# Moving the gates, the differences and some schedule slots in a two-layer kernel with Mamba-type mixers

### What does this kernel compute?

```python
def _L0_attn_ref(x, W_z, W_params, conv_w, W_dt, b_dt, A_log, D, W_out):
    z = x @ W_z.T
    params = x @ W_params.T
    dt_unproj = params[..., :r]
    C_proj = params[..., r + n:]
    dt = jax.nn.softplus(dt_unproj @ W_dt.T + b_dt)
    xc = jax.lax.conv_general_dilated(x.transpose(0, 2, 1), conv_w, (1,), [(k - 1, 0)], ...)
    u = jax.nn.silu(xc.transpose(0, 2, 1))
    A = -jnp.exp(A_log)
    A_tilde = jnp.exp(dt[..., None] * A[None, None])
    ...
    def step(h, inp):
        a, bt, uu = inp
        h_new = a * h + bt * uu[..., None]
        return (h_new, h_new)
    ...
    y = jnp.einsum('bln,blen->ble', C_proj, h)
    y_ssm = y + u * D
    y_gated = y_ssm * jax.nn.silu(z)
    return y_gated @ W_out.T
```

```python
        def _mamba(x, Win, convw, convb, Wx, Wdt, bdt, Alog, Dp, Wout):
            xz = x @ Win
            xi, z = jnp.split(xz, 2, axis=-1)
            xi = jax.nn.silu(_causal_dwconv(xi, convw, convb))
            xdbc = xi @ Wx
            ...
            dt = jax.nn.softplus(dt_in @ Wdt + bdt)
            A = -jnp.exp(Alog)
            y = _selective_scan(xi, dt, A, Bm, Cm, Dp)
            return y * jax.nn.silu(z) @ Wout
```

### What was edited?

In `mixer0`: the differences `du` go from VectorE to GpSimd, which waits for the first column of `u`; VectorE splits the C rows before it looks at `u`; ScalarE keeps the parameter rows before both Silus; the four gate Silus go from ahead of the scans to the top of unit 1 in ScalarE's list, and the last two gate products on TensorE wait for the end of both shape steps. In `mixer1`: the order of the four `par` products (both halves of the sum for the first 512 positions, then both for the second), `keep_par` of the first half one slot earlier, `soft` and `times_u` of group 2 some slots earlier, and two or three slots of the layer norm of the last pass one earlier.

```diff
--- before.py
+++ after.py
@@ -426,6 +426,11 @@
             selectors(pool, k, sel_built)
             pool.sem_inc(pooled_ready, 1)
             for b in range(B):
+                u = u_of(b)
+                for c in range(C):
+                    pool.wait_ge(u_first, b * C + (c + 1))
+                    pool.tensor_tensor(du[:, c, :], u[:, c, 1:L + 1], u[:, c, 0:L], ALU.subtract).then_inc(du_ready, 1)
+
                 def drives(i):
                     pool.wait_ge(mask_ready, b * UNITS + (i + 1))
                     pool.tensor_tensor(r.drive[:, i % 3, :], r.drive[:, i % 3, :], part(du, i // NS),
@@ -437,7 +442,6 @@
                     pool.wait_ge(r.sum_done, CREDIT + b * UNITS + (i - 1))
                     pool.tensor_tensor(r.prod[:, i % 2, :], r.h[:, i % 3, :], c_row[:], ALU.mult).then_inc(pooled_ready, 1)
 
-                pool.wait_ge(du_ready, (b + 1) * C)
                 drives(0)
                 for i in range(UNITS):
                     if i + 1 < UNITS:
@@ -458,17 +462,13 @@
                 act.wait_ge(r.scan_done, CREDIT + b * UNITS)
                 for c in range(C):
                     act.activation(u[:, c, 1:L + 1], k.xn[:, c, b, 0:L], ACT.Copy, scale=taps[:, c, 0:1]).then_inc(tap0, 1)
-                def silu_u(c):
-                    act.wait_ge(tap_done, b * 6 + 3 * (c + 1))
-                    act.activation(u[:, c, 1:L + 1], u[:, c, 1:L + 1], ACT.Silu).then_inc(u_ready, 1)
-
-                act.preload_act_table_set("silu_and_others")
-                silu_u(0)
                 act.wait_ge(par_ready, b + 1)
                 act.wait_ge(rows_kept, b + 1)
                 act.activation(dtin, flatb[64:128, 0:L], ACT.Copy).then_inc(par_kept, 1)
                 act.activation(rows, flatb[0:32, 0:L], ACT.Copy).then_inc(par_kept, 1)
-                silu_u(1)
+                for c in range(C):
+                    act.wait_ge(tap_done, b * 6 + 3 * (c + 1))
+                    act.activation(u[:, c, 1:L + 1], u[:, c, 1:L + 1], ACT.Silu).then_inc(u_ready, 1)
                 act.preload_act_table_set("natural_log_exp_and_others")
                 act.wait_ge(r.sum_done, CREDIT + b * UNITS)
                 act.wait_ge(out_ready, 1 + b * G)
@@ -488,13 +488,14 @@
                     act.activation(part(dt, g, 1), ex[s], ACT.Identity, bias=one[:, 0:1]).then_inc(one_more, 1)
                     act.activation(lg[s], ex[s], ACT.Ln, bias=one[:, 0:1]).then_inc(log_done, 1)
 
-                act.preload_act_table_set("silu_and_others")
-                for g in range(G):
-                    act.wait_ge(z_ready, b * G + (g + 1))
-                    if g == 0 and b:
-                        act.wait_ge(gated, b * G)
-                    act.activation(part(zs, g), flatb[:, z_bank[g] * TT:z_bank[g] * TT + TC], ACT.Silu).then_inc(gate_ready, 1)
-                act.preload_act_table_set("natural_log_exp_and_others")
+                def gates():
+                    act.preload_act_table_set("silu_and_others")
+                    for g in range(G):
+                        act.wait_ge(z_ready, b * G + (g + 1))
+                        if g == 0 and b:
+                            act.wait_ge(gated, b * G)
+                        act.activation(part(zs, g), flatb[:, z_bank[g] * TT:z_bank[g] * TT + TC], ACT.Silu).then_inc(gate_ready, 1)
+                    act.preload_act_table_set("natural_log_exp_and_others")
 
                 def masked(i):
                     c = blocks[i // NS][0]
@@ -528,6 +529,8 @@
                 for i in range(UNITS):
                     if i == 0:
                         act.wait_ge(step_ready, b * C + C)
+                    if i == 1:
+                        gates()
                     act.wait_ge(r.scan_done, CREDIT + b * UNITS + (i - 1) if i else CREDIT + b * UNITS)
                     decays(i)
                     if i + 1 < UNITS:
@@ -583,14 +586,12 @@
                     if b:
                         add_out(b - 1, 2 * c)
                         add_out(b - 1, 2 * c + 1)
+                dve.wait_ge(par_kept, b * 2 + 2)
+                split_rows(dve, split, b, rows, parts, None, mid, rest)
+
                 for c in range(C):
                     dve.wait_ge(u_ready, b * C + (c + 1))
                     dve.tensor_copy(u[:, c, 0:1], u[:, c, 1:2]).then_inc(u_first, 1)
-                    dve.wait_ge(u_first, b * C + (c + 1))
-                    dve.tensor_tensor(du[:, c, :], u[:, c, 1:L + 1], u[:, c, 0:L], ALU.subtract).then_inc(du_ready, 1)
-                dve.wait_ge(par_kept, b * 2 + 2)
-                split_rows(dve, split, b, rows, parts, None, mid, rest)
-
                 if b:
                     dve.wait_ge(saved, b * C * NS)
                 for c in range(C):
@@ -748,6 +749,7 @@
                 pe.wait_ge(step_ready, b * C + 1)
                 row_sums(2)
                 row_sums(3)
+                pe.wait_ge(step_ready, b * C + C)
                 gate_rows(2)
                 gate_rows(3)
                 pe.wait_ge(sel_built, 4)
@@ -1166,7 +1168,7 @@
             if p + 1 < passes:
                 for n, s in enumerate((25, 27, 32, 33, 34, 36, 38, 40)):
                     order.append((s, 0, ("xi", p + 1, n // 2, n % 2)))
-                order += [(47, 0, ("par", p + 1, 0)), (48, 0, ("par", p + 1, 1))]
+                order += [(47, 0, ("par", p + 1, 0)), (49, 0, ("par", p + 1, 1))]
                 order += [(53, h, ("dt", p + 1, 0, h)) for h in range(2)]
             for _, _, key in sorted(order):
                 self.number[key] = len(self.number)
@@ -1419,7 +1421,7 @@
                     ins.then_inc(pooled_ready, 1)
 
             def side(p, s):
-                for g, at in ((1, (10, 14)), (2, (22, 26)), (3, (30, 34))):
+                for g, at in ((1, (10, 14)), (2, (18, 22)), (3, (30, 34))):
                     if 0 <= p < NP and s in at:
                         times_u(p, g, at.index(s))
                 if p + 1 < NP and s in (60, 62):
@@ -1618,7 +1620,7 @@
                                 silu_u(p + 1, g)
                         act.preload_act_table_set("natural_log_exp_and_others")
                 if ahead:
-                    if s == 50:
+                    if s == 49:
                         keep_par(p + 1, 0)
                     if s == 51:
                         keep_par(p + 1, 1)
@@ -1746,7 +1748,7 @@
                 if behind:
                     if s == 2:
                         gate_y(p - 1, 3)
-                    for hf, at in enumerate(((17, 20, 21, 22, 32, 33), (29, 41, 46, 47, 48, 49))):
+                    for hf, at in enumerate(((17, 19, 20, 21, 32, 33), (28, 41, 46, 47, 48, 49))):
                         if s == at[0]:
                             near_root(p - 1, hf)
                         if s == at[1]:
@@ -1757,7 +1759,7 @@
                             if s == at[4 + c]:
                                 joined(p - 1, hf, c)
                 if own:
-                    for g, at in ((1, (5, 6, 8)), (2, (15, 16, 19)), (3, (24, 25, 26))):
+                    for g, at in ((1, (5, 6, 8)), (2, (14, 15, 16)), (3, (24, 25, 26))):
                         if s in at:
                             soft(p, g, at.index(s))
                 if ahead:
@@ -1929,7 +1931,7 @@
                         if s == s0:
                             xi(p + 1, n // 2, n % 2)
                     if 47 <= s < 51:
-                        par(p + 1, (s - 47) % 2, (s - 47) // 2)
+                        par(p + 1, (s - 47) // 2, (s - 47) % 2)
                     if s == 53:
                         step_rows(p + 1, 0)
```

### What does the profiler show before the change?

One profiled execution on the slowest core, in us unless ns is written; L12 is line 12 of the kernel. 1 busy time (PEld: TensorE's weight loads), 2 busy tenths in 40 slices (PEclk: granted clock), 3 DMA queues, 4 the chain that ended last, 5 costly groups with the idle time before them and its releaser, 6 DMA issues. The chain is left out here.

```text
span 3560.8 us, 25524 instructions
## 1 busy us (share of the span) xinstructions
PE 2853.2 (80%) x7878; PEld 1211.0 (34%) x7878; DVE 2828.2 (79%) x2238; ACT 1825.7 (51%) x2455; POOL 2236.6 (63%) x1082
## 2 busy tenths in 40 slices
PE   5777777665567888898798897897888987689899
PEld 2223222453223333333333333333333332244344
DVE  4999999542279999999999999999999999345300
ACT  4776676232355655555655555555565554233311
POOL 3597399001248898899888899898898888100000
PEclk8899899887779999899999899899999899899999
DMA  1011011247424454454554545454555455301000
GB/s 57 30 47 42 20 53 48 79 147 283 132 94 167 167 177 165 166 180 164 177 185 166 179 169 174 167 177 165 179 174 175 171 173 205 103 24 36 12 18 24
DMA packets 164647, 451.39 MB, mean 127 GB/s; under 512 B 23328, under 2 KB 52192, under 8 KB 164480
## 3 DMA queue, kind: packets, MB, share of 16 engines
q1 hardware_dynamic: 158752, 428.79, 35.3%
q0 software_dynamic: 5760, 20.97, 1.5%
HBM read 414.85 MB, written 34.87 MB: 126 GB/s over the span
## 5 line engine op out<-in xcount | busy, mean ns | idle before, releaser
L1406 POOL TENSOR_TENSOR mix_prod<-mix_spread,mix_h 128x1024 f32<-128x1024 f32 x512 | 1367.0, 2672 | 244.0 <-DVE mix_h L1812 127.2
L1906 PE MATMUL mix_banks<-mix_prod,kept_ident 128*128 128x512 f32 x2048 | 1059.4, 644 | 81.8 <-POOL mix_prod L1406 56.4
L1456 ACT ACTIVATE mix_side_in<-mix_dt,mix_neg_a 128x1024 f32<-128x1024 f32 x384 | 437.6, 1140 | 305.2 <-DVE mix_h L1812 301.7
L1906 PEld LDWEIGHTS mix_banks<-mix_prod,kept_ident 128*128 128x128 f32 x2048 | 406.9, 203 | 520.8 <-issue 306.4
L1798 DVE TENSOR_TENSOR mix_banks<-mix_banks,mix_dtu 128x1024 f32<-128x1024 f32 x384 | 467.1, 1216 | 9.0 <-PE mix_banks L1896 4.7
L1812 DVE TENSOR_TENSOR_SCAN mix_h<-mix_side_in,mix_state,mix_banks 128x1024 f32<-128x1024 f32 x192 | 450.6, 2347 | 17.4
L1812 DVE TENSOR_TENSOR_SCAN mix_h<-mix_side_in,mix_banks 128x1024 f32<-128x1024 f32 x192 | 438.9, 2286 | 18.8 <-ACT mix_side_in L1456 1.3
L1896 PE MATMUL mix_banks<-mix_parts,kept_sel 96*128 96x512 bf16 x768 | 250.4, 410 | 242.5 <-DVE mix_h L1812 235.1
L431 POOL TENSOR_TENSOR mix_drive<-mix_drive,mix_du 128x1024 f32<-128x1024 f32 x128 | 304.7, 2396 | 149.4 <-ACT mix_drive L502 149.3
L1416 POOL TENSOR_TENSOR mix_side_in<-mix_spread,mix_dtu 128x512 f32<-128x512 f32 x256 | 337.5, 1318 | 0.1
L654 DVE TENSOR_TENSOR_SCAN mix_h<-mix_banks,mix_state,mix_drive 128x1024 f32<-128x1024 f32 x128 | 296.1, 2339 | 12.8 <-POOL mix_drive L431 7.1
(11 more groups left out here) (258 smaller groups left out, 4371.5 us busy)
## 6 DMA issues: line engine op xcount, KB each, us to landing
mix_spread<-c_rows SPq DMA_DIRECT2D x640, 512.0 KB, 3.7
mix_c_row<-c_rows SPq DMA_DIRECT2D x40, 512.0 KB, 3.5
exa_f<-f SPq DMA_DIRECT2D x32, 512.0 KB, 6.8
slot_outputs<-exa_inter POOLq DMA_DIRECT2D x32, 512.0 KB, 7.0
ln_zp<-slot_outputs SPq DMA_DIRECT2D x8, 2048.0 KB, 10.3
first_acc<-xT SPq DMA_DIRECT2D x8, 512.0 KB, 3.5
x_scratch<-first_acc POOLq DMA_DIRECT2D x8, 512.0 KB, 3.4
fw_scratch<-mix_res SPq DMA_DIRECT2D x8, 512.0 KB, 6.2
```

The source lines that it names most:

```text
L1406: pool.tensor_tensor(prod[:, un % 2, :], spread[:, i % SLOTS, :], h[:, un % HR, :], ALU.mult).then_inc(prod_ready, 1)
L1456: act.activation(drive[un % 2] if pooled(un) else side_in[:, un % 2, :], dt[:, at // NS, :], ACT.Exp, scale=neg_a[:, way(p), at:at + 1]).t ...
L1906: mm = pe.matmul(y_bank[:, hf, :], k.ident[:], half(prod[:, un % 2, :], hf), start=False, stop=True, skip_group_check=True)
```

### How fast was the old version?

| what | value |
|---|---|
| median of 3 runs | 3554.87 us (3553.26 to 3562.53) |
| the profiled execution's own time | 3562.53 us |
| its span in the profile | 3560.8 us |
| VectorE busy | 2828.2 us (79%) |
| TensorE busy | 2853.2 us (80%) |
| GpSimd busy | 2236.6 us (63%) |
| ScalarE busy | 1825.7 us (51%) |
| VectorE scans and drives of `mixer1` (L1812, L1798) | 450.6 + 438.9 + 149.3 + 145.4 + 467.1 us |
| mean granted TensorE clock | 0.915 of full speed |

### Did it help?

The edit cost 1.0% of the run time.

The changed kernel takes 3593.03 us (median of 4 runs, 3589.76 to 3596.41), the kernel before beside it 3554.77 us. The ratio is 1.0101, interval 1.0082 to 1.0121: 38 us slower, where +15 was forecast with a range up to 3581.

A forecast was written before the change was run, and what follows sets the result against it. VectorE ends last in the first mixer's set-up, and the moved gates lose their cover: 21 - 5.5 + 1.5 = about +17 us for both batches, with -2 us for the second mixer. Predicted 3570 us, range 3558 to 3581.

The forecast's parts named there:

- this mechanism: First mixer's set-ups: gates moved behind the first decay are no longer hidden; +9.9 us second batch, about +11 first.
- the largest item: First mixer's set-up: last two gate products, waiting for the shape steps, take 7.13 of 17.4 us before the first product.
- The gate products themselves: TensorE in the first mixer's set-ups: last two gate products take 7.13 us in the second batch, 8.83 in the first.
- The first failed step: First mixer's set-ups: differences leaving VectorE and earlier row splits credited about 4 us first batch, 1.5 second.
- contention: First mixer's set-ups: GpSimd working beside VectorE may cost 1 to 2 us back, entered as +1.5.
- ScalarE's softplus chain: First mixer's second set-up: behind both Silus and a table load it becomes the next bound, limiting credit to 1.5 us.
- The second failed step: Second mixer's new schedule: -2 us for smaller waits over eight passes.
- The wait that the forecast looked at: Second mixer, each pass: VectorE waits 1.83 us before a gate for TensorE's sum; moved slots do not remove its cause.

### Why the forecast had the direction right and the size too small

**The main cause is the gates, which the change takes out of the shadow of VectorE's set-up.** The changed kernel is 1.0101 times the kernel before; with the gates alone put back it is 1.0041 times, and the kernel before with the gates alone moved is 1.0066 times, +22 us. In the traces, the time from VectorE's last shape step to its first product grows from 8.7 and 7.5 us to 20.0 and 19.3 us, 23 us for both batches: two waits of VectorE for the second decay, together 27.6 us, are new, and two waits for GpSimd's first drive, together 7.1 us, are gone. The forecast had this mechanism (+21 us by its sum), and it gave the direction.

- **What of the gates costs.** The forecast said that the last two gate products, run behind the shape steps, are the largest item. With only the Silus of gates 2 and 3 late and their products early, the first mixer grows by 5.7 us instead of 23.1, and the whole kernel by 2 us, inside the interval (0.9989 to 1.0024). So the late position of the products is about three quarters of it. What holds them is the late Silus and not the new wait of TensorE for both shape steps, which the forecast and the description of the change name: the products of gates 2 and 3 write the banks of gates 0 and 1 and wait for their Silus in the kernel before too, and in the changed kernel they start 4.7 us after the shape steps, released by the first Silu. No run took that wait out alone.
- **The gate products themselves were mis-sized in the second batch.** 7.13 us was taken from the kernel before; late, they took 8.81 us (in the first batch 9.52, where the forecast had 8.83). The windows of the two kernels show why (us, then busy us of PE, PEld, DVE, ACT and POOL, then the granted clock of TensorE as a share of full speed, DMA share, GB/s): in the changed kernel TensorE does nothing for 15.6 us ahead of the products, the clock is at the low level, 0.50 or 1.2 GHz, in the last 5.5 of them, and it is 0.80 on average through the products. In the kernel before it was 1.00, the high level, 2.4 GHz, through them.

```profile
435.50:444.30 8.80, 8.79 (x16) 3.57 (x16) 0.00 (x0) 1.80 (x2) 0.00 (x0) 0.80 0.00 0
430.00:435.50 5.50, 0.00 (x0) 0.02 (x1) 3.16 (x2) 4.63 (x5) 2.34 (x1) 0.50 0.00 1
```

```profile
401.50:408.70 7.20, 7.13 (x17) 2.94 (x16) 6.96 (x6) 1.05 (x2) 0.00 (x0) 1.00 0.00 1
```

- **The first failed step: the differences on GpSimd were booked as a gain.** The forecast gave 5.5 us for the differences leaving VectorE and for the earlier row splits, less 1.5 for contention. That is a net gain of 4 us where the runs show a loss of 4 to 5: with the differences back on VectorE the first mixer is 4.1 us shorter (576.2 to 572.1), and 4.6 us shorter where the gates are back as well (552.4 to 547.8). VectorE saves 4.6 us in each batch and stands blocked for longer: two state writes of 128x16 that take 0.37 us together took 3.72 us in the first set-up and 7.16 in the second, and a step-size operation of 1.23 us took 4.43. That is 3.35 + 3.2 = 6.6 us lost in the first set-up and 6.8 in the second, against 4.6 saved in each: +4.2 for both. The forecast allowed 1 to 2 us for GpSimd beside VectorE; each meeting is a wait for the rest of the GpSimd instruction, and there are several. Where the gates are back, the 4.6 us are spent otherwise: VectorE's blocked work is almost hidden in the first set-up (66.7 us from the first convolution step to the first product, 66.4 with the differences on VectorE), and in the second the last two gate products take 9.62 us instead of 7.13, so that the gates end last there and 11.3 us instead of 7.5 pass before the first product. What slowed TensorE's clock there (0.74) was not followed. The moved row splits gave next to nothing: with gates and differences back, the first mixer is 547.8 us against 548.4. In the second set-up VectorE then no longer waits 2.7 us for a Silu, but 3.3 us for the parameter rows that the splits read; a wait for ScalarE's softplus chain, which the forecast named as the next bound, does not come up.
- **The same block, a second time.** With the gates out of the way, the first masked drive comes about 9 us earlier, counted from the end of the shape steps, while VectorE still has a difference step ahead. GpSimd's drive starts first and the step takes 4.31 instead of 2.29 us, in both batches, also where only the gates were moved. The forecast has no term for it. From the first product to the last of a batch the changed kernel is shorter (202.1 to 199.4 us and 201.8 to 200.3 us), 4.2 us for both batches, which hides it in the sum; where that comes from was not followed.
- **The second failed step: the second mixer was booked as -2 us.** Its new schedule alone takes the kernel to 1.0019 times (1.0002 to 1.0037), +5 us. The trace offers one cause: of the four slots of the layer norm that were moved one ahead, the one of the root step (29 to 28) puts it onto the heels of ScalarE's root, for which it then waits 0.87 us, seven more waits and 6.5 us in all. That these waits are the whole cost is argued, not shown: the slots were only moved together, and the second mixer's stretch in the traces is no longer than before (2006.8 against 2007.9 us). The wait that the forecast looked at, 1.83 us before a gate, is 0.3 to 4.6 us in the eight passes, 14.2 us in all, and 12.2 us after the change. The forecast looked at the waits that the kernel had, and not at those that an earlier slot would make. With only this schedule put back in the changed kernel the ratio was 1.0094 (1.0069 to 1.0118), which agrees but does not separate it.
- **The parts together.** Gates alone +0.66%, schedule alone +0.19%, and the differences +0.15% (1.0041 with the gates back, 1.0026 with both back): 1.00%, where 1.01% was measured. The last two have intervals about as wide as themselves, so that close a match is partly luck. In the traces: 27.8 us in the first mixer, where the forecast had 17; with the 5 us measured for the schedule that makes 33 of the 38 us, and the rest is not placed.

The range, 3558 to 3581, ended 12 us too low, since it left 1 to 2 us for blocked VectorE work and nothing for new waits in the second mixer.

### What carries over to other kernels?

Work off the critical path is free only where it stands: before moving it behind a join, add up its whole chain from that point (here table load, Silu, products, Silu, table load: 13.6 us in the second set-up, 433.05 to 446.68) and ask which engine would then have nothing to do. Before an elementwise operation goes from VectorE to GpSimd, look at what VectorE runs at that moment; an operation of 0.2 us that meets one of 3.6 us takes 3.6. And a step moved to an earlier slot pays only if its input is there: compare the end of the producer with the new start, for each slot moved.

### What did the runs show of the hardware?

VectorE and GpSimd did not slow each other; one waited for the other's instruction to end. With a GpSimd subtraction of 3.6 us running, a VectorE operation on 128x16 values took 3.59 us (0.23 alone), and one of 1.23 us on two SBUF operands took 4.43. Beside GpSimd's first drive, an addition that takes 2.35 us alone, a VectorE operation of 2.29 us took 4.31. It went the other way round too: with VectorE's gate multiplication first, GpSimd's drive of 2.36 us took 3.24.

```profile
208.43 1.23 DVE L673 TENSOR_TENSOR mix_turn<-mix_turn,mix_zs 128x1024 f32<-128x1024 f32 x1
```

```profile
208.63 3.24 POOL L436 TENSOR_TENSOR mix_drive<-mix_drive,mix_du 128x1024 f32<-128x1024 f32 x1 [0.35 <-ACT mix_drive L503]
```

Scans and products of the units, with one operand in PSUM, kept their 2.34 and 1.26 us beside a busy GpSimd. The Trainium skill, SBUF — State Buffer, section "Who interferes with whom", says the same: a VectorE instruction with two SBUF inputs contends with a GpSimd instruction that reads SBUF, and the one that issues first has the shared port for its whole length. By that rule these traces agree, with 4.43 and 4.31 us for the VectorE side and 3.24 us for the GpSimd side.
